# Transposing the second normalisation by DMA instead of on TensorE in a recurrent layer with a routed feed-forward

### What is the reference?

```python
# per sequence x[2048, 2048]
xa = layernorm(x)
xn = rmsnorm(xa)
gate = silu(xn @ Wga.T) * (xn @ Wgb.T)
f = sigmoid(xn @ Wf.T + bf);  z = (xn @ Wz.T) * sigmoid(xn @ Wzg.T)
h = scan(h_t = f_t * h_(t-1) + z_t)                # bf16
x1 = x + xa + (gate * h) @ Wout.T + bout
h2 = layernorm(x1)                                 # the second normalisation
sc = h2 @ Wr.T                                     # 32 scores a token
g = softmax(sc) kept for the top 2, made to sum to 1
out = x1 + (g * (h2 @ U)) @ V * (0.9 + 0.2 * g @ sigmoid(attr @ Wa))   # U: 2048 -> 32 x 16
```

### What does the change do?

For chunks 0 to 13 the transpose of `h2` leaves TensorE: SyncE issues one transposing DMA from `h2` in SBUF to `h2t` in SBUF (128 x 2048 bf16, 512 KB), behind the load of x for chunk c+2. No copy out of PSUM is needed for these chunks. Chunks 14 and 15 keep the transposes on TensorE. In the loop `transpose_gu` of c-2 moves from behind the first block to behind the second, V of c-2 from behind the second to behind the third, scores and U of c-1 from behind the third to behind the fourth. ScalarE's and VectorE's steps are put in the matching order; the normalisation of chunk c on VectorE stands ahead of the routing of c-1. V uses banks 4, 5, 6, 4 instead of 6, 4, 5, 6.

```diff
@@ -58,7 +58,7 @@
 
 def v_bank(c, n):
 
-    return n if c >= NC - 3 else (6, 4, 5, 6)[n]
+    return n if c >= NC - 3 else (4, 5, 6, 4)[n]
 
 
 def step_bank(h):
@@ -225,6 +225,7 @@
     b_ld = signal("b_ld", 16)
     g_ld = [signal(f"g_ld{b}", 16) for b in range(2)]
     x2_ld = [signal(f"x2_ld{b}", 16) for b in range(2)]
+    h2t_ld = [signal(f"h2t_ld{b}", 16) for b in range(2)]
     out_st = [signal(f"out_st{b}", 16) for b in range(4)]
 
     pe_aw = signal("pe_aw")
@@ -338,10 +339,20 @@
         load_x2(e, 1)
         load_g(e, 1)
         e.dma_start(out=v_sb, in_=vb_h[:, :]).then_inc(uv_ld[1].sem, uv_ld[1].mark("all"))
+        def h2t_dma(c):
+            e.wait_ge(act_ln2.sem, act_ln2.at("h2", c))
+            e.wait_ge(dve_ln2.sem, dve_ln2.at("h2", c))
+            if c >= 2:
+                e.wait_ge(pe_route.sem, pe_route.at(c - 2, "hu"))
+            e.dma_start_transpose(out=h2t[c % 2].rearrange("p (k t) -> p k t", k=KD), in_=h2[c % 2]
+                                  ).then_inc(h2t_ld[c % 2].sem, h2t_ld[c % 2].mark(c))
+
         for c in range(NC):
             if c + 2 < NC:
                 e.wait_ge(dve_x1.sem, dve_x1.at(c, 3))
                 load_x2(e, c + 2)
+            if c < NC - 2:
+                h2t_dma(c)
             if c % 2 == 1 and c // 2 + 2 < 8:
                 e.wait_ge(pe_wout.sem, pe_wout.at(c, 3))
                 if c == 3:
@@ -503,25 +514,26 @@
                                    start=(k == 0), stop=(k == 3))
                 ins.then_inc(pe_v.sem, pe_v.mark(c, n))
 
-        def transpose_h2(c, v):
-
+        def transpose_h2(c):
             e.wait_ge(act_ln2.sem, act_ln2.at("h2", c))
             e.wait_ge(dve_ln2.sem, dve_ln2.at("h2", c))
-            if v >= 0:
-                e.wait_ge(dve_out.sem, dve_out.at(v, 1))
+            e.wait_ge(dve_out.sem, dve_out.at(NC - 4, 3))
             for k in range(KD):
-                if k == 8 and v >= 0:
-                    e.wait_ge(dve_out.sem, dve_out.at(v, 2))
                 ins = e.transpose(psb[4 + k // 8][:, (k % 8) * 128:(k % 8 + 1) * 128],
                                   h2[c % 2][:, k * 128:(k + 1) * 128], idbf[:])
             ins.then_inc(pe_h2t.sem, pe_h2t.mark(c))
 
-        def scores_and_u(c, v):
-
-            e.wait_ge(dve_ln2.sem, dve_ln2.at("h2t", c))
-            e.wait_ge(act_ln2.sem, act_ln2.at("h2t", c))
-            if v >= 0:
-                e.wait_ge(dve_out.sem, dve_out.at(v, 3))
+        def scores_and_u(c):
+            if c < NC - 2:
+                e.wait_ge(h2t_ld[c % 2].sem, h2t_ld[c % 2].at(c))
+                if c >= 1:
+                    e.wait_ge(dve_out.sem, dve_out.at(c - 1, 2))
+            else:
+                e.wait_ge(dve_ln2.sem, dve_ln2.at("h2t", c))
+                e.wait_ge(act_ln2.sem, act_ln2.at("h2t", c))
+            if c >= 1:
+
+                e.wait_ge(dve_route.sem, dve_route.at(c - 1, "gu"))
             ht = h2t[c % 2]
             for k in range(KD):
                 ins = e.matmul(sc_ps, ht[:, k * 128:(k + 1) * 128], wr_sb[:, k * NE:(k + 1) * NE],
@@ -534,34 +546,32 @@
 
         for c in range(NC - 1):
             wout(e, c, 0)
+            wout(e, c, 1)
             if c >= 2:
                 transpose_gu(c - 2)
-            wout(e, c, 1)
+            wout(e, c, 2)
             if c == 2:
                 e.wait_ge(uv_ld[1].sem, uv_ld[1].at("all"))
             if c >= 2:
                 v_of(c - 2, range(4))
-            if c >= 1:
-                transpose_h2(c - 1, c - 2)
-            wout(e, c, 2)
+            wout(e, c, 3)
             if c == 1:
                 e.wait_ge(uv_ld[0].sem, uv_ld[0].at("all"))
             if c >= 1:
-                scores_and_u(c - 1, c - 2)
-            wout(e, c, 3)
+                scores_and_u(c - 1)
 
         wout(e, NC - 1, 0)
         transpose_gu(NC - 3)
         wout(e, NC - 1, 1)
-        transpose_h2(NC - 2, NC - 4)
+        transpose_h2(NC - 2)
         wout(e, NC - 1, 2)
         wout(e, NC - 1, 3)
-        scores_and_u(NC - 2, NC - 4)
+        scores_and_u(NC - 2)
         v_of(NC - 3, range(4))
-        transpose_h2(NC - 1, NC - 4)
+        transpose_h2(NC - 1)
         transpose_gu(NC - 2)
         v_of(NC - 2, range(1))
-        scores_and_u(NC - 1, NC - 4)
+        scores_and_u(NC - 1)
         v_of(NC - 2, range(1, 3))
         transpose_gu(NC - 1)
         v_of(NC - 2, range(3, 4))
@@ -702,7 +712,7 @@
                          ).then_inc(act_ln2.sem, act_ln2.mark("shift", c))
             e.wait_ge(act_ln2.sem, act_ln2.at("shift", c))
             if c >= 2:
-                e.wait_ge(pe_h2t.sem, pe_h2t.at(c - 2))
+                e.wait_ge(h2t_ld[c % 2].sem, h2t_ld[c % 2].at(c - 2))
             e.activation(h2[c % 2][:, 0:1024], x1[c % 4][:, 0:1024], AF.Identity,
                          bias=w[:, 5:6], scale=w[:, 4:5]).then_inc(act_ln2.sem, act_ln2.mark("h2", c))
 
@@ -727,21 +737,17 @@
 
         for c in range(NC - 1):
             if c >= 1:
-                h2_of(c - 1)
-            if c >= 2:
-                gut_of(c - 2)
-            if c >= 1:
                 bias_of(c, 3)
             bias_of(c + 1, 0)
             bias_of(c + 1, 1)
-            if c >= 1:
-                h2t_of(c - 1)
+            if c >= 2:
+                gut_of(c - 2)
             bias_of(c + 1, 2)
+            h2_of(c)
             if c >= 1:
                 exp_of(c - 1)
-        h2_of(NC - 2)
+        bias_of(NC - 1, 3)
         gut_of(NC - 3)
-        bias_of(NC - 1, 3)
         h2t_of(NC - 2)
         h2_of(NC - 1)
         exp_of(NC - 2)
@@ -936,16 +942,14 @@
         for c in range(NC - 1):
             x1_of(c, 0)
             x1_of(c, 1)
+            x1_of(c, 2)
             if c >= 2:
                 add_v(e, c - 2)
-            if c >= 1:
-                h2t_half(e, c - 1)
-            x1_of(c, 2)
+            x1_of(c, 3)
+            norm2(e, c)
             if c >= 1:
                 route_head(e, c - 1)
                 route_tail(e, c - 1)
-            x1_of(c, 3)
-            norm2(e, c)
         x1_of(NC - 1, 0)
         x1_of(NC - 1, 1)
         h2t_half(e, NC - 2)
```

### Where does the old version spend its time?

One profiled execution on the slowest core, in us unless ns is written; L12 is line 12 of the kernel. 1 busy time (PEld: TensorE's weight loads), 2 busy tenths in 40 slices (PEclk: granted clock), 3 DMA queues, 4 the chain that ended last, 5 costly groups with the idle time before them and its releaser, 6 DMA issues.

```text
span 1410.4 us, 19905 instructions; the slowest of 8 cores (1406.7 to 1410.4 us)
## 1 busy us (share of the span) xinstructions
PE 1352.7 (96%) x6757; PEld 636.5 (45%) x6890; DVE 812.3 (58%) x1401; ACT 356.8 (25%) x726; POOL 60.9 (4%) x73
## 2 busy tenths in 40 slices
PE   2799999999999999999999999999999999999998
PEld 1354444444444444444444444444444444444444
DVE  4656675465557546545654664655475555555555
ACT  4583221212112121221211122121123232232321
POOL 3331000000000000000000000000000000000000
PEclk9899999999999999999999999999999999999999
DMA  9953566319264282551851322143196244232422
GB/s 236 300 93 61 109 105 90 60 27 143 41 91 89 34 116 46 90 75 31 120 90 31 66 55 41 24 88 59 57 294 235 62 144 131 102 132 74 146 90 90
DMA packets 31969, 139.89 MB, mean 99 GB/s; under 512 B 2656, under 2 KB 17152, under 8 KB 18944
## 3 DMA queue, kind: packets, MB, share of 16 engines
q0 software_dynamic: 7248, 59.94, 27.5%
q1 hardware_dynamic: 24000, 72.36, 15.7%
q10 hardware_dynamic: 624, 6.33, 1.4%
HBM read 174.43 MB, written 36.70 MB: 150 GB/s over the span
## 4 chain that ended last, share of the span: by engine, by line
PE 92%; DMA 3%; ACT 3%; issue 1%; DVE 1%; POOL 0%; ACTq 0%; SPq 0%; DVEq 0%; POOLq 0%
PE ps L412 64%; PE ps L584 16%; PE ps L531 4%; PE ps L501 4%; DMA aop<-x 3%; PE ps L402 3%; ACT aop L607 2%; PE ps L515 1%; PE ps L527 0%; PE ps L389 0%; ACT L595 0%; ACT L633 0%; PE ps L488 0%; ACT sg L633 0%; DVE stats L762 0%
## 5 line engine op out<-in xcount | busy, mean ns | idle before, releaser
L412 PE MATMUL ps<-aop,wset 128*128 128x512 bf16 x4116 | 902.2, 379 | 4.4
L412 PEld LDWEIGHTS ps<-aop,wset 128*128 128x128 bf16 x4200 | 410.9, 98 | 495.6
L584 PE MATMUL ps<-aop,wset 128*128 128x512 bf16 x872 | 201.4, 379 | 3.1 <-ACT ps L615 1.9
L671 ACT ACTIVATE cu<-ps 128x512 f32<-128x512 f32 x75 | 44.7, 597 | 354.8 <-PE ps L412 343.2
L584 PEld LDWEIGHTS ps<-aop,wset 128*128 128x128 bf16 x896 | 86.4, 98 | 101.0 <-issue 2.3
L633 ACT ACTIVATE sg<-ps 128x512 bf16<-128x512 f32 x128 | 74.2, 596 | 162.6 <-DVE ps L889 67.1
L883 DVE TENSOR_TENSOR cu<-ps,cu 128x512 f32<-128x512 f32 x75 | 51.8, 691 | 95.8 <-PE ps L412 89.9
L898 DVE TENSOR_TENSOR ps<-ps,cu 128x512 f32<-128x512 f32 x75 | 52.1, 695 | 77.5 <-PE ps L412 77.5
L889 DVE TENSOR_TENSOR ps<-ps,cu 128x512 f32<-128x512 f32 x75 | 52.5, 700 | 72.6 <-PE ps L412 71.9
L886 DVE TENSOR_TENSOR cu<-ps,cu 128x512 f32<-128x512 f32 x75 | 51.9, 692 | 69.2 <-PE ps L412 68.5
L402 PE MATMUL ps<-aop,wset 128*128 128x512 bf16 x311 | 76.1, 403 | 11.1 <-POOL og L278 6.5
(11 more groups left out here) (107 smaller groups left out, 818.9 us busy)
## 6 DMA issues: line engine op xcount, KB each, us to landing
wset<-wp POOLq DMA_DIRECT2D x45, 1024.0 KB, 9.9
aop<-x SPq DMA_DIRECT2D x16, 1024.0 KB, 18.0
wob<-wo POOLq DMA_DIRECT2D x4, 2048.0 KB, 28.6
wset<-x SPq DMA_DIRECT2D x8, 1024.0 KB, 6.5
fh<-x SPq DMA_DIRECT2D x8, 1024.0 KB, 7.1
gs<-og SPq DMA_DIRECT2D x28, 256.0 KB, 7.4
wset<-gs SPq DMA_DIRECT2D x8, 896.0 KB, 9.5
aop<-wob ACTq DMA_DIRECT2D x3, 2048.0 KB, 17.2
```

Source lines behind the costliest of these rows:

```text
L412: ins = e.matmul(out, w_op(m, wop)[:, kk * 128:(kk + 1) * 128], a_op(i, op)[:, kk * H:(kk + 1) * H], start=(kk == 0 and name in ("P1", "P6 ...
L584: ins = e.matmul(ps[n][:], tokens, wo_sb[n][:, k * 512:(k + 1) * 512], start=False, stop=(k == KD - 1), skip_group_check=True)
```

### What were the times without the change?

| | |
|---|---|
| time, median of 3 (us) | 1411.37 (1411.21 to 1411.8) |
| the profiled execution's own time (us) | 1412.0 |
| its span, slowest core (us) | 1410.4 (cores 1406.7 to 1410.4) |
| PE busy | 1352.7 us, 96% |
| DVE, ACT, POOL busy | 58%, 25%, 4% |
| chain that ended last, shares | PE 92%, DMA 3%, ACT 3%, DVE 1%, issue 1% |
| SyncE's and ScalarE's plain DMA queue (q1) | 72.36 MB, 15.7% of 16 DMA engines |

### Did it help?

New time over old: 0.9982, so close to no change.

| | before | changed |
|---|---|---|
| time, median of all 22 executions (us) | 1412.17 | 1410.32 |
| ratio, 95% interval | | 0.9982 (0.9975 to 0.9989) |
| spans of the cores in the profiled execution (us) | 1406.7 to 1410.4 | 1404.0 to 1408.8 |
| busy DVE / ACT (us) | 812.3 / 356.8 | 802.9 / 344.5 |
| packets / MB on SyncE's queue (q1) from 1040 us on | 6,450 / 46.03 | 35,583 / 53.47 |

The kernel is faster, by 0.18% or 2.5 us, and not by the 11 us that were forecast; the time lies inside the range, but 9.8 us above the 1400.5 us that were forecast. The ratio, and the 2.5 us worked out from it, leave out the disturbed executions, 1 of the 22 before and 7 of the 22 of the changed kernel, which the medians of the table include.

What follows compares the result with a forecast made beforehand. Behind the product stage the kernel was taken to be bound by TensorE. From 1411.4 us, less 12.5 for the transposes, plus 1.5 for the two ends, came 1400.4 us; predicted 1400.5 us, range 1396 to 1424.

Steps and rivals of the forecast that it cites:

- TensorE bounds the chunk: Chunks behind the product stage: TensorE hardly waits, so removing 16 transposes saves about 0.9 us a chunk, 12.5 us in all.
- The transpose fits in the room that the new order gives: Steady chunk: the 512 KB transposing DMA, estimated at 5.4 us, has about 16 us before the scores want its tile.
- The strongest way to the other side: SyncE's queue: a 20 us transpose makes it need 28.5 us a chunk, time near 1499 us; slower had 0.25.
- 1 to 2 us are lost at the two ends: First transpose queues behind loads of U and V; last chunk's small transposes come one block after U: 1.5 us added.
- The room of 13 us for the DMA: Time left for the transpose before the scores if it first lets the load of x, 7.1 us, land.

### Why was the prediction right on the chunk and wrong on the sum?

The prediction was 1400.5 us, a gain of 11 us; the change gained 2.5 us (ratio 0.9982, interval 0.9975 to 0.9989). That is within 0.2%, an outcome that had been given a chance of 0.07. The range of 1396 to 1424 us holds the measured 1410.3, but no step of the prediction leads there.

The main cause: the first of the 14 transposing DMAs stood in SyncE's queue behind the 2 MB load of the matrix V and a 1 MB load of x, landed 13.9 us after its issue instead of 4.4 to 5.1, and held TensorE for 6.4 us (mean of eight cores) ahead of the first scores, which read the transposed tile. TensorE came out of the stop at a lower granted clock, so the next 16 matmuls took 5.6 us instead of 3.6. Together that is 8.4 us of the 12.5 us that the shorter chunks won. With the load of V put behind the first transpose, and nothing else, the wait was 0 to 0.6 us, the matmuls took 3.61 us and the ratio fell from 0.9982 to 0.9929, by 7.5 us.

Point by point:

- *TensorE bounds the chunk, and taking 16 transposes out of it saves about 0.9 us in each of 14 chunks, 12.5 us.* Right: the chunk went from 22.24 to 21.35 us.
- *The transpose fits in the room that the new order gives.* Right for the steady chunks: estimated 5.4 us, measured 4.4 to 5.1 from issue to landing, in about 16 us between the normalised rows being ready and the scores that read the transposed tile. The estimate took a load of 896 KB in 9.5 us for the slowest plain transfer; stores of 1 MB took 11.7 us, which would have made it 5.9, and nothing hangs on the difference.
- *The strongest way to the other side, a transpose of 20 us in small pieces.* It does move in small pieces (over the second half the queue went from 6,450 to 35,583 packets), but in a steady chunk it moves at 208 to 221 GB/s, so the 512 KB take 2.5 to 3 us of the queue (an estimate from that rate). The queue's busy share over the second half rose from 37.0% to 48.2%, so it kept its room. The Trainium skill, page "DMA: Bandwidth & Descriptors", section "Latency and other measured facts", gives 261 GB/s for a transposing DMA with a non-contiguous middle dimension; the trace shows less.
- *1 to 2 us are lost at the two ends.* This is the step that failed. Both places were named, the first transpose behind the large loads and the small transposes in the last chunk, and the term was 1.5 us; they cost 6.4 + 2.0 + 1.8 = 10.2 us. The room of 13 us for the DMA was worked out for a steady chunk, in which only one load of x is in front. At the first chunk the load of V was in front as well, and for the first 2.7 us a load of the gated state (the load of U had landed); from 1060 to 1085 us the queue was busy for 97.2%. The trace of before held what was needed (start, us, engine, line, operation; then the loads with us from issue to landing):

```profile
1053.54 0.73 SPq L340 DMA_DIRECT2D aop<-vb  x1
...
1062.41 0.33 SPq L363 DMA_DIRECT2D wset<-x  x1
...
1072.57 0.55 PE L527 MATMUL ps<-wr_sb,aop 128*128 128x32 bf16 x16
...
aop<-vb SPq DMA_DIRECT2D x1, 2048.0 KB, 22.4
...
wset<-x SPq DMA_DIRECT2D x1, 1024.0 KB, 16.1
...
```

  V landed at 1075.9 us and the x behind it at 1078.5, so a transpose behind both could not land before that. The first scores could have begun at 1075.1 (1072.6 in the kernel before, less 0.9 for the transposes, plus 3.45 for the fourth block). That is a wait of 3.4 us at the least; with the 2.3 us by which the transpose then landed behind x it is 5.7, where 6.0 were measured on the same core. No such sum was made.
- *The clock was not in the sum.* TensorE's granted clock was 1.00 up to the stop, and 0.69 in the mean of the 6 us behind it, part at 1.2 GHz. The stop cost a third more than its own length (2.0 on 6.4 us).
- *The last chunk.* Its small transposes come one block after U while VectorE first makes the next normalisation: 1.8 us of wait. With the routing of that one chunk put first, the wait fell to the 0.4 us that the kernel before has, and the ratio went to 0.9968 (0.9956 to 0.998), 2.0 us better than the change alone; the intervals of the two ratios overlap, so the vanished wait is the surer sign.

With both repairs the kernel took 1399.8 us, 0.9914 of before, 12.1 us of gain: what the shorter chunks alone are worth. Whether the order of V, scores and U does anything of its own was not tried apart; the steady chunks leave nothing for it to explain, since 22.24 less the 0.89 us of the transposes is the 21.35 us measured.

That a transpose waits for plain loads issued before it on the same queue fits what the Trainium skill says, page "DMA: Bandwidth & Descriptors", section "Two DMAs through the same engine are not ordered": within one queue of one DMA engine the descriptors start in order. The runs agree: with V and x in front the first transpose landed 13.9 us after its issue, with only V in front 11.4 us, with only x in front 7.8 us (each in the timeline of one core).

### What carries over to other kernels?

When work moves from an engine to a DMA queue, price the first and the last use apart from the steady one: list what is in that queue when the first transfer is issued, read from the trace of before when it lands (or add up its bytes at the queue's rate), and compare with the time at which the user wants it. A large load that is needed later than the first small transfer belongs behind it. When a chunk's order is turned, follow the turned order through the last iteration too, where the slack of the loop is missing.

### What did the runs show of the hardware that was not expected?

- Issuing a transposing DMA holds SyncE far longer than a plain one: 1.9 to 3.1 us in the steady chunks against 0.33 us for most plain loads of 1 MB. The first one held it for 11.4 us with V and x in front, 8.4 us with only V, and 5.5 us with only x: the more bytes in front, the longer.
- The transposes move at some two thirds of the rate of plain loads. Here are the GB/s of the changed kernel from 1168 to 1180 us, 0.3 us to a figure; the load of x moves first (up to 1175.0), the transpose behind it:

```profile
GB/s 0 0 0 0 0 0 0 0 0 55 137 300 273 410 246 355 355 437 410 382 109 151 218 221 209 218 216 217 208 116 0 24 0 0 96 215 48 0 24 239
```

  The transpose shows as the run of 208 to 221 GB/s; plain loads moved at 332 GB/s in the mean from 1062 to 1076 us. The 2.3 us between the landings of x and of the first transpose are not its own time: in them the queue moved 157 GB/s, or 0.36 of its 0.52 MB, so its first pieces had moved before the last ones of x. The Trainium skill, page "Advanced Engine Details and Errata", section "X-Bar Transpose (TRN2)", puts transposing DMAs near the rate of plain ones, at 350 to 400 GB/s; here it was less, and the measurement decides.
- With only the load of x put behind the first transpose, a stop of TensorE of 2.3 to 4.2 us was still followed by slower matmuls of U on seven of eight cores (4.7 to 5.3 us against 3.61). The eighth stood still for 2.7 us and kept 3.61, while one that stopped for 2.3 us did not, so the length of the stop alone does not tell.
